# Attention and whitening on one core: one block for all stages, the fallback branch last, and three split blocks of eight in place of four

## What was changed

Opening, stream and whitening become parts of one block; semaphores take the place of the barriers. The opening multiplies raw x by raw weights in full precision and interleaves g with the first chunks. Block 4 of each tile's eight is no longer split, and the step tables move. There are three Newton steps instead of four, with a looser test. The fold and the turning of whitening tile 0 go into the closing, and the branch, now with a second fold and a second whitening inside, comes after everything.

```diff
-NEWTON_STEPS = 4
-SETTLED = 1e-9
+NEWTON_STEPS = 3
+SETTLED = 1e-8
...
-    PROJ_STEPS = (1, 5, 11, 17, 21, 25, 33, 37)
-    MOMENT_STEPS = (15, 29, 43, 59)
+    PROJ_STEPS = (1, 5, 11, 17, 21, 25, 33, 39)
+    MOMENT_STEPS = (15, 31, 47, 59)
     TURN_STEP = 51
-    XHI_STEPS = (3, 11, 16, 19, 28, 32, 34, 42)
-    STACK_STEPS = (10, 13, 19, 21, 27, 28, 36, 40)
-    SPLIT = (0, 2, 4, 5)
-    REST_ON_VECTOR = (4,)
-    HALF_ON_SCALAR = (4, 5)
+    XHI_STEPS = (1, 11, 16, 19, 24, 31, 33, 44)
+    STACK_STEPS = (10, 15, 19, 21, 24, 30, 36, 42)
+    SPLIT = (0, 2, 5)
+    REST_ON_VECTOR = ()
+    HALF_ON_SCALAR = (5,)
...
+                def theta_phi(k):
+                    if k >= 4:
+                        pe.wait_ge(o_thlo, k - 3)
+                        pe.wait_ge(o_phipool, k - 3)
...
+                    pe.wait_ge(o_x[k], 16)
+                    for cc in range(CC):
+                        last = pe.matmul(banks[k % 4], w3[:, cc, :], raw_of(k)[:, cc, :], start=(cc == 0),
+                                         stop=(cc == CC - 1))
+                    last.then_inc(o_tp, 1)
...
+                for k in range(TILES):
+                    theta_phi(k)
+                for kind, k in order:
+                    if kind == "g":
+                        project_g(k)
+                    elif kind == "chunk":
+                        scores(k)
+                    else:
+                        turn_g()
...
-                        k = projected(q, XHI_STEPS, 2)
+                        k = projected(q, XHI_STEPS, 3)
...
-                        if b == 6 and t >= 1:
+                        if b == 5 and t >= 1:
                             store_y(t - 1)
...
+                    first.tensor(pe)
...
+                    white.tensor(pe)
...
-                        k = due(q - 2, "turn_g")
+                        k = due(q - 4, "turn_g")
...
-                        k = due(q - 10, "turn_g")
+                        k = due(q - 11, "turn_g")
...
-                        if b == 6 and t >= 1:
+                        if b == 7 and t >= 1:
                             sum_y(t - 1)
...
+                    if half == 1 and i >= NEWTON_STEPS - 2:
+                        b = i - NEWTON_STEPS + 2
+                        pe.wait_ge(landed[0], 16)
+                        for j in range(NC):
+                            last = pe.transpose(acc[:, b * NT + j * P:b * NT + (j + 1) * P],
+                                                y_slots[0][:, j, b * P:(b + 1) * P], ident[:, :])
...
-        opening()
+        first = opening()
         stream(0, closing=True)
...
         with nc.If(rows < P):
             eliminate(nc, sem("s_elim"), a_mat, elim, diag, rinv, mult, dcol, below, ident,
                       w_inv, w_invT, b_mat, x_mat, w_10, ps_st, ps_oy)
-        fold(nc, sem("s_fold"), w_inv, w_10, wg, wgT, wgT_hi, wgT_lo, gam, bet, mean, bias, ident, ps_st, ps_oy)
-
-
-        whiten(nc, ctx, landed, yN, outT, y_slots, out_sb, ps_scores, ps_st, ps_oy, ident, wgT_hi, wgT_lo, bias,
-               x_hi, x_lo, B * TILES, TILES)
+            fold(nc, sem("s_fold"), w_inv, w_10, wg, wgT, wgT_hi, wgT_lo, gam, bet, mean, bias, ident, ps_st, ps_oy)
+            with nc.Block() as block:
...
+                @block.tensor
+                def _(pe):
+                    again.tensor(pe)
```

More of the change, by code:

```diff
@@ new lines, in scalar, with split_x, theta_hi, phi_hi @@
+            def scalar(act):
+                def split_x(k):
+                    act.wait_ge(o_x[k], 16)
+                    act.copy(x_hi[:, k % 2, :, :], raw_of(k)).then_inc(o_xhi, 1)
+                def theta_hi(k):
+                    act.wait_ge(o_tp, k + 1)
+                    act.copy(theta[0:SHIFT, 0, tile_cols(k)], banks[k % 4][0:SHIFT, :]).then_inc(o_thhi, 1)
+                def phi_hi(k, n):
+                    act.wait_ge(o_phipool, k + n)
+                    act.copy(phi[0:DA, 0, pool_cols(k, n)], first_pool[:, pool_cols(k, n)]).then_inc(o_phihi, 1)
+                    act.copy(phi[DA:2 * DA, 0, pool_cols(k, n)], first_pool[:, pool_cols(k, n)]).then_inc(o_phi2, 1)
+                def exp_sum(k):
+                    t, j = divmod(k, NC)
+                    act.wait_ge(o_max, k + 1)
+                    if k >= 2:
+                        act.wait_ge(o_z, k - 1)
+                    act.activation(dump[:, k % 2, :], areas[k], ACT.Exp,
+                                   bias=neg_max[:, t % TURNS, j:j + 1].bitcast(F32),
+                                   accum_out=total[:, t % TURNS, j:j + 1]).then_inc(o_z, 1)
+                for k in range(2):
+                    act.dma_start(w3[:, :, k * DA:(k + 1) * DA],
+                                  w_theta.rearrange("(a p) d -> p a d", p=P)).then_inc(o_w, 16)
+                act.wait_ge(o_ones, 1)
+                for buf in range(2):
+                    act.copy(phi[SHIFT:SHIFT + 1, buf, :],
+                             ones[SHIFT:SHIFT + 1, 0:1].to_broadcast([1, M])).then_inc(o_shift, 1)
+                for k in range(TILES - 1):
+                    theta_hi(k)
+                phi_hi(0, EARLY)
+                theta_hi(TILES - 1)
+                phi_hi(EARLY, TILES - EARLY)
+                split_x(TILES)
+                split_x(TILES + 1)
+                for kind, k in order:
+                    if kind == "chunk":
+                        exp_sum(k)
+                    elif kind == "turn":
+                        act.wait_ge(o_gT, 1)
+                        act.copy(g_val[:, 0, :, :].rearrange("p m d -> p (m d)"), ps_scores[:, 0, :]
+                                 ).then_inc(o_gval, 1)
@@ new lines, in vector, with window, pooled, pool_phi @@
+            def vector(dve):
+                def window(ap):
+                    return ap.rearrange("p (r h w v) -> p r w h v", r=ROWS // 2, h=2, v=2)
+                def pooled(ap):
+                    return ap.rearrange("p (r w) -> p r w", r=ROWS // 2)
+                def pool_phi(k):
+                    dve.wait_ge(o_tp, k + 1)
+                    dve.tensor_reduce(pooled(first_pool[:, pool_cols(k)]), window(banks[k % 4][SHIFT:, :]),
+                                      AX.XY, ALU.max).then_inc(o_phipool, 1)
+                def theta_lo(k):
+                    dve.wait_ge(o_thhi, k + 1)
+                    dst = theta[DA:2 * DA, 0, tile_cols(k)]
+                    dve.tensor_tensor(dst, banks[k % 4][DA:2 * DA, :], dst.bitcast(F32), ALU.subtract
+                                      ).then_inc(o_thlo, 1)
+                def phi_lo(k, n):
+                    cols = pool_cols(k, n)
+                    dve.wait_ge(o_phihi, 1 if k == 0 else 2)
+                    dve.tensor_tensor(phi[2 * DA:3 * DA, 0, cols], first_pool[:, cols],
+                                      phi[0:DA, 0, cols].bitcast(F32), ALU.subtract).then_inc(o_philo, 1)
+                def pool_g(k):
+                    dve.wait_ge(o_g, k + 1)
+                    dve.tensor_reduce(pooled(g_pool[:, k, :]), window(banks[k % 4]), AX.XY, ALU.max
+                                      ).then_inc(o_gpool, 1)
+                def maximum(k):
+                    t, j = divmod(k, NC)
+                    dve.wait_ge(o_scores, k + 1)
+                    dve.tensor_reduce(neg_max[:, t % TURNS, j:j + 1], areas[k], AX.X, ALU.max,
+                                      negate=True).then_inc(o_max, 1)
+                def split_g():
+                    dve.wait_ge(o_gval, 1)
+                    dve.tensor_copy(g_hi[:, 0, :, :], g_val[:, 0, :, :]).then_inc(o_ghi, 1)
+                    dve.wait_ge(o_ghi, 1)
+                    dve.tensor_tensor(g_lo[:, 0, :, :], g_val[:, 0, :, :], g_hi[:, 0, :, :].bitcast(F32),
+                                      ALU.subtract).then_inc(o_glo, 1)
+                dve.memset(y_split[:, Y_RING - 2, :, :].bitcast(F32), 0.0).then_inc(o_zero, 1)
+                dve.wait_ge(o_w, 64)
+                both = w3[:, :, 2 * DA:4 * DA]
+                dve.tensor_copy(w_tp[:, :, 0:2 * DA], both).then_inc(o_whi, 1)
+                dve.wait_ge(o_whi, 1)
+                dve.tensor_tensor(w_tp[:, :, 2 * DA:4 * DA], both, w_tp[:, :, 0:2 * DA].bitcast(F32), ALU.subtract
+                                  ).then_inc(o_wlo, 1)
+                dve.wait_ge(o_wg, 16)
+                dve.tensor_copy(w_g_hi[:, :, :], w_gs[:, :, :]).then_inc(o_whi, 1)
+                for k in range(TILES - 1):
+                    pool_phi(k)
+                    theta_lo(k)
+                pool_phi(TILES - 1)
+                phi_lo(0, EARLY)
+                theta_lo(TILES - 1)
+                phi_lo(EARLY, TILES - EARLY)
+                for kind, k in order:
+                    if kind == "g":
+                        pool_g(k)
+                    elif kind == "chunk":
+                        maximum(k)
+                        if k == LEAD - 1:
+                            split_g()
@@ L605, in third_theta @@
```

(160 more changed lines are left out.)

533 lines of the change are left out of this document (197 added, 336 removed).

## The program it belongs to

```python
# x: (16, 64, 64, 256) float32
theta = (x @ w_theta).reshape(B, H * W, 32)
phi   = maxpool2x2(x @ w_phi).reshape(B, H * W // 4, 32)
g     = maxpool2x2(x @ w_g).reshape(B, H * W // 4, 128)
attn  = softmax(theta @ phi.T)                       # 4096 x 1024 for each image
y     = sigma * ((attn @ g) @ w_out) + x
# whitening over all 65536 positions
f     = y_flat - mean(y_flat)                        # 256 x 65536
ff    = (1 - 1e-3) * f @ f.T / (n - 1) + 1e-3 * eye
out   = (inv(cholesky(ff)) @ f) * gamma + beta
```

## Baseline

| what | value |
| --- | --- |
| median of three runs | 2549.21 us |
| profiled execution, its own time and its span | 2551.26 us, 2549.3 us |
| TensorE (PE) busy | 2466.4 us (97%) |
| VectorE (DVE) busy | 1964.5 us (77%) |
| ScalarE (ACT) busy | 1849.5 us (73%) |
| GpSimd (POOL) busy | 1470.4 us (58%) |
| first 60 us: PE, DVE, ACT, POOL busy | 35.90, 44.09, 31.82, 30.61 us |
| 2180 to 2300 us (whitening): PE busy, DMA share, rate | 120.00 us, 1.00, 354 GB/s |
| L877 ACT cast e_hi, mean of one | 620 ns |
| L1007 DVE subtraction e_lo, mean of one | 955 ns |
| L986 DVE row maximum, L860 ACT exponential, mean of one | 1219, 1115 ns |

### One profiled run, no edit

The page is one execution under the profiler, slowest core; times in us unless marked ns, Lnnn a source line. Parts: engine busy times, 40 slices in busy tenths (PEclk is TensorE's granted clock), DMA queues, the critical chain, the costliest instruction groups (busy, mean ns, idle before and its releaser), DMA issues. The chain is left out here.

```text
span 2549.3 us, 37122 instructions
## 1 busy us (share of the span) xinstructions
PE 2466.4 (97%) x11016; PEld 1841.0 (72%) x11016; DVE 1964.5 (77%) x2608; ACT 1849.5 (73%) x3222; POOL 1470.4 (58%) x1163
## 2 busy tenths in 40 slices
PE   6999999999999999999999999999999998999998
PEld 4676767676767777777767777777777766888887
DVE  7778788888888887878787878787878764666665
ACT  5777778787778787877777777878787770555555
POOL 5566767676767666666666767666666660111111
PEclk8999999999999999999999999999999999999999
DMA  2455555555455555555554555545554544999995
GB/s 99 120 137 139 137 139 137 135 140 130 134 130 142 130 137 129 146 127 148 124 147 124 140 135 134 140 134 130 145 124 119 123 115 168 338 355 356 357 355 207
DMA packets 197695, 414.72 MB, mean 163 GB/s; under 512 B 91152, under 2 KB 95376, under 8 KB 197520
## 3 DMA queue, kind: packets, MB, share of 16 engines
q1 hardware_dynamic: 160800, 278.94, 35.4%
q0 software_dynamic: 36720, 133.71, 21.6%
HBM read 201.66 MB, written 134.22 MB: 132 GB/s over the span
## 5 line engine op out<-in xcount | busy, mean ns | idle before, releaser
L860 ACT ACTIVATE dump<-ps_scores,neg_max 128x1024 bf16<-128x1024 f32 x503 | 560.9, 1115 | 267.5 <-DVE neg_max L986 267.0
L868 ACT ACTIVATE e_val<-ps_st 128x512 f32<-128x512 f32 x1024 | 598.6, 598 | 177.7 <-PE ps_st L735 173.3
L986 DVE TENSOR_REDUCE neg_max<-ps_scores 128x1 fp32r<-128x1024 f32 x503 | 613.0, 1219 | 97.3 <-PE ps_scores L698 94.8
L1130 POOL TENSOR_TENSOR e_lo<-e_val,e_hi 128x512 fp32r<-128x512 f32 x384 | 518.6, 1351 | 289.6 <-ACT e_hi L877 269.1
L764 PE MATMUL ps_oy<-e_val,g_val 128*128 128x512 f32 x1024 | 531.4, 600 | 0.0
L735 PE MATMUL ps_st<-theta,phi 97*128 97x512 f32 x1024 | 494.9, 484 | 8.3 <-PEq L237 5.7
L1142 POOL TENSOR_TENSOR y_split<-y_val,y_split 128x1024 fp32r<-128x1024 f32 x127 | 305.1, 2402 | 207.8 <-DVE y_split L1041 203.9
L698 PE MATMUL ps_scores<-phi,theta 96*128 96x512 f32 x1006 | 363.2, 442 | 37.8 <-ACT dump L860 30.0
L1112 POOL TENSOR_TENSOR x_lo<-x_raw,x_hi 128x1024 fp32r<-128x1024 f32 x118 | 282.0, 2395 | 39.0 <-ACT x_hi L829 38.4
L698 PEld LDWEIGHTS ps_scores<-phi,theta 96*128 96x128 f32 x1006 | 185.8, 190 | 155.2 <-issue 80.9
L735 PEld LDWEIGHTS ps_st<-theta,phi 97*128 97x128 f32 x1024 | 194.7, 190 | 138.8 <-ACT e_val L868 61.4
(11 more groups left out here) (234 smaller groups left out, 4978.0 us busy)
## 6 DMA issues: line engine op xcount, KB each, us to landing
x_nat<-in_xN SPq DMA_DIRECT2D x128, 512.0 KB, 7.1
y_sum<-y_val POOLq DMA_DIRECT2D x127, 512.0 KB, 5.7
y_spill<-y_val SPq DMA_DIRECT2D x127, 512.0 KB, 5.9
x_raw<-in_xT SPq DMA_DIRECT2D x122, 512.0 KB, 4.0
theta<-y_spill SPq DMA_DIRECT2D x64, 512.0 KB, 6.3
y_split<-y_spill SPq DMA_DIRECT2D x64, 512.0 KB, 6.4
out<-y_val POOLq DMA_DIRECT2D x64, 512.0 KB, 6.1
out<-x_nat POOLq DMA_DIRECT2D x64, 512.0 KB, 6.1
```

What stands on the lines that cost most here:

```text
L860: act.activation(dump[:, k % 2, :], half_of("chunk", k), ACT.Exp, bias=neg_max[:, t % TURNS, j:j + 1].bitcast(F32), accum_out=total[:, t % ...
L868: act.activation(e_val[:, q % RING, :], ps_st[:, q % 2, :], ACT.Exp).then_inc(s_e, 1)
L986: dve.tensor_reduce(neg_max[:, t % TURNS, j:j + 1], half_of("chunk", k), AX.X, ALU.max, negate=True).then_inc(s_max, 1)
L1130: pool.tensor_tensor(e_lo[:, splits(q) % SPLIT_RING, :], e_val[:, q % RING, :], e_hi[:, splits(q) % SPLIT_RING, :].bitcast(F32), ALU.subtr ...
```

## A guess before measuring

TensorE, busy 489.69 of 500 us in the stream, was taken to set the kernel. From 2549 us, stream -15, opening -15 and closing -16 gave 2503 us, range 2478 to 2534 us.

## Measured

About level: a run takes 0.28% less time than it did.

The changed kernel takes 2542.98 us (median of 11 runs, 2538.25 to 2548.32) against 2548.42 us of the kernel before in the same comparison. The medians differ by 5.4 us; the ratio of the runs is 0.9972, 95% interval 0.9962 to 0.9982, which makes some 7 us. Forecast were 2503 us and a range of 2478 to 2534 us.

A forecast was written before the change was run, and what follows sets the result against it.

The forecast's parts named there:

- the stream's idle time: In the stream, TensorE idles about 60 us over 2050; lighter engines and new steps were to remove over half, 35 us.
- the stream, which was to become 15 us shorter: Stream's net term, -15 us: 20 us more TensorE matmul work against 35 us less idle time.
- One more full-precision block costs TensorE 0.16 us a tile, 20 us in all.: In the stream, a full-precision block takes 0.86 us against 0.70 split; over 128 tiles TensorE gains 20 us of work.
- maximum, exponential, next chunk: Chain in the stream from which TensorE's idle time was said to come: 19.9 us in 1000.
- The opening, "-15 us": Before the stream: raw full-precision tiles, no hi/lo casts of x, no barrier behind; end near 42 us instead of 57.
- the closing, "-16 us": Between stream and whitening: two Newton steps of some 2.5 us and two block boundaries go, fold and turning overlap; -16 us.
- What is won before the whitening arrives at the end: Whitening runs at 354 to 357 GB/s and is left alone by the change, so earlier savings reach the end.
- The second whitening: Strongest slower case: three Newton steps leave over 1e-8, all is whitened again, about 374 us, near 3180; slower overall 0.05.
- the 300 us that were put on the elimination: In the branch, elimination over 256 pivots was put at some 300 us, should three Newton steps not suffice.

## Review

### Why the prediction was wrong

**The main cause.** The change was forecast to save 46 us and saved 5 to 7. The step that failed is the stream's idle time: TensorE was put to lose some 60 us there to waits and a lowered clock, and 35 us of them were to go. None went. TensorE's waits in the stream sum to 38.6 us before and 41.9 us after, the mean clock is 0.988 and 0.990, and the stream, which was to become 15 us shorter, became 19.7 us longer in the profile (2051.3 to 2071.0 us). The largest part of that is the new step tables. With every step put back and all else of the change kept, the waits were 26.1 us and the kernel took 2525.1 us instead of 2543.0 us, a ratio to the kernel before of 0.9896 instead of 0.9972. With only the places of loads, stores, sums and g splits put back and the tables left new, it stayed at 2540.0 us. So the tables take back some 15 to 18 us of a change whose other parts bring about 26 us.

The tables are not the whole miss. With the old steps the kernel is still 22 us above the forecast: its stream is 1.8 us longer than that of the kernel before (2053.1 against 2051.3 us) instead of 15 us shorter, and some 8 us are lost around the whitening.

**How the tables cost it.** Once in each image VectorE's small subtraction for phi, 0.28 us when it runs alone, meets GpSimd's subtraction of x, 2.4 us alone and 2.84 us here, and takes 2.37 us, ending 0.14 us behind it. The row maximum, the exponential and TensorE's next chunk of scores follow late. This meeting is in the old tables too (TensorE waits 2.0 us there in each of 15 images of the kernel before), and the new ones make it worse: the theta subtraction in front of it is also held, beside GpSimd's work on the exponentials, and takes 1.72 us instead of the 0.97 us that the kernel with all steps old shows at that place. TensorE's wait is 2.44 us in all 15 images, against 1.84 us in 11 and 0.9 us in 4 with all steps old, where the two instructions start within 0.01 us of each other in all images but one, and VectorE's at times comes first. The Trainium skill says in "SBUF — State Buffer", section "SBUF: two separate sides", that VectorE and GpSimd share one pair of ports, which the instruction that starts first holds to its end while the other engine is blocked, and that a VectorE instruction with two SBUF inputs takes part in this against a GpSimd instruction that reads SBUF. By that rule the subtraction runs only when GpSimd's has ended; the trace agrees, with 2.37 us when it starts 0.61 us behind GpSimd's and 0.28 us when it starts first. Moving one split of x by three steps (ScalarE's cast, GpSimd's subtraction and the load behind them), and nothing else, took the phi subtraction down to 0.65 us and TensorE's wait from 2.44 to 0.71 us, and the kernel to 2521.8 us.

**"Over half of the idle time will go with the lighter engines and the new steps, 35 us."** This lumped two things of opposite sign. The lighter engines alone are real: with three split blocks and nothing else, the kernel before went from 2550.6 to 2539.7 us, TensorE's waits from 38.6 to 23.8 us and the mean clock from 0.988 to 0.991. The forecast for both together, 20 us more matmul time against 35 us less idle time, was -15 us net; the lighter engines alone brought -10.9 us. The new steps were taken for a help without a look at which operations they bring together, and were a loss.

**"One more full-precision block costs TensorE 0.16 us a tile, 20 us in all."** The start-to-start distances still say 0.86 against 0.70 us. The runs give the sign and a coarse size. From one long wait to the next, in images in which the clock does not fall, TensorE is busy 126.15 us in the kernel before and 127.53 us with three split blocks alone: 1.4 us more, where eight tiles of 0.16 us make 1.3. In the changed kernel it is 126.44 us with the fourth split block put back and 126.99 us without it: 0.6 us more. For 16 images that makes an estimated 9 to 22 us. It can't be told closer, as the busy time moves with the waits: with one x split moved the same matmuls are busy 127.69 us. A first theory after the result took this 20 us for the whole answer, as the stream had become longer by just 19.7 us. Dearer matmuls with no saving beside them do make that sum, but the saving was not missing because lighter engines bring none: with the fourth split block put back the changed kernel took 2555.3 us, 12 us more instead of 20 us less, since waits grew from 41.9 to 54.2 us. The lighter engines' saving and the tables' loss happened to be of like size.

**The wait's cause was read one step too short.** The prediction read "maximum, exponential, next chunk" from the releaser column and took it for load. A busy time of 80% does not make a wait of 2.0 us at one fixed place of each image; a single late instruction does. The row of the long phi subtraction, 2.50 us, was in the trace of the kernel before.

**The opening, "-15 us", and the closing, "-16 us", held.** The stream's first matmul moved from 60.4 to 43.4 us, and from the stream's end to whitening's first product it takes 38.6 us instead of 54.7 us.

**"What is won before the whitening arrives at the end" missed by 8.5 us.** The test and the jump, which stood before the fold, now stand behind the last store with nothing to hide them: 9.1 us from its issue to the end instead of 4.9 us. With the branch left out it is 4.9 us again. The other 4.3 us are in whitening's start: the first tile's product now begins before the second tile is turned, so that the second product starts 7.4 us behind the first (2153.03 and 2160.38 us) instead of 3.0 us.

**Three Newton steps were enough.** The second whitening, whose risk was put at about 3180 us, does not appear in the profile; so no run shows the 300 us that were put on the elimination.

**What stays open.** Both ends together should bring 24.6 us by the profile; between the kernel before with three split blocks and the changed kernel with all steps old the medians differ by only 14.6 us, and the stream of the latter is 9.7 us longer in the profiled executions (2053.1 against 2043.4 us). Some 3 us of this lie before the first image's wait. Some 5 us are the clock's by estimate: it stood at the lower level for 23.9 us of that stream against 13.3 us. Why it fell more often there is not known. Nor was it tried which entry of the tables delays VectorE against GpSimd; the one that was moved, step 19, is the same in both tables.

### What to carry to other kernels

A wait that recurs with the same length at the same place of each round is a chain, not a load: follow it back through every late engine until a row takes longer than its twin elsewhere, and look at what runs beside it. Where VectorE's and GpSimd's SBUF operations sit in a hand-made table of steps, judge a new table by the short VectorE operation that TensorE's wait leads back to. The mean over all of them is no guide: with one x split moved the phi subtractions take 906 ns on average, against 862 ns in the kernel before, and the kernel is some 29 us faster. And when a change joins a known cost with a table's hoped-for gain, give them separate terms, with a sign of their own.

### What the runs showed that was not expected

- A small VectorE operation can be recorded eight times as long as it needs (2.37 against 0.28 us) and count as busy time, so that an engine looks loaded where it is held: 14.5 us of VectorE's busy time in 1000 us vanished with the old steps (783.06 to 768.53 us), with its operations unchanged. Held time off the chain costs nothing that shows: the fastest kernel has 786.26 us.
- Some thousandths of a microsecond part the held subtraction from the free one. With all steps old, the phi subtraction took 0.28 us in the four images in which it is recorded as starting with GpSimd's or ahead of it, and 2.54 us in the eleven in which it is recorded 0.006 to 0.008 us behind. With three split blocks alone in the kernel before, it took 0.28 us at 0.003 to 0.005 us behind (5 images) and 2.54 us at 0.008 to 0.011 us (10 images).
- The long wait costs more than its length, through TensorE's clock. An image with no drop takes 129.87 us; one whose granted clock was 0.98 on average, since it stood at the lower of its two levels (1.2 instead of 2.4 GHz) for a stretch from about the end of the wait on, takes 132.63 us. With the wait at 0.71 us, the mean clock of the execution rose from 0.990 to 0.998.
- Of 1.73 us of waiting removed in each image, only some 0.8 us stayed removed in images without a drop in clock.
